# Expert loops written out, and an expert's rows loaded in three parts

### Which function is being tuned?

```python
x = x + _L0_xattn_ref(_layernorm(x, axis=-1), ctx_1024, ctx_1024, fside_BxSxS2_0, mask_BxSxS2_ik1, ...)
x = x + _L0_ffn_ref(_layernorm(x, axis=-1), ...)

# in _L0_ffn_ref
C = int(math.ceil(T * K / E * CF))
probs = jax.nn.softmax(xt @ gate_w + gate_b, axis=-1)
top_w, top_i = jax.lax.top_k(probs, K)
w = top_w / jnp.sum(top_w, axis=-1, keepdims=True)
...
xe = jnp.zeros((E, C, D), x.dtype).at[flat_e, pos_d].add(x_rep, mode='drop')
he = jax.nn.gelu(jnp.einsum('ecd,edf->ecf', xe, w1) + b1[:, None, :], approximate=False)
ye = jnp.einsum('ecf,efd->ecd', he, w2) + b2[:, None, :]
y_flat = ye[flat_e, jnp.minimum(pos, C - 1)] * valid[:, None].astype(x.dtype)
y = (y_flat.reshape(T, K, D) * w[..., None]).sum(axis=1)
```

### Which lines change?

The loops over experts of TensorE, ScalarE, VectorE and GpSimd become Python loops over 32 experts, so that every expert's instructions stand in the program; so does SyncE's. Registers that held the number of the expert become constants. The transposing load of 1280 rows becomes three, of rows 0 to 511, 512 to 1023 and 1024 to 1279, each with a semaphore of its own. Each waits only until the group of the expert before that read the same part of `xT` has gone through the up-projection, and TensorE waits ahead of each group for that group's part. The load of the words no longer waits for the up-projection; for expert 0 it comes after the first part of the rows.

```diff
--- before.py
+++ after.py
@@ -53,6 +53,7 @@
 MASK_SCALE = 32768.0
 MASK_HI, MASK_LO = 30512.0, 5.578125
 GROUPS = [(0, 512), (512, 512), (1024, CAP - 1024)]
+ROW_GROUPS = [(0, 512), (512, 512), (1024, ROWS - 1024)]
 UNITS = TT * DC
 FILL_PARTS, FILL_STEP = 4, 3
 FIRST, LAST, LAG = 8, NB - 2, 7
@@ -288,7 +289,7 @@
 
         words_loaded, w1_loaded, w2_loaded = sem("words_loaded"), sem("w1_loaded"), sem("w2_loaded")
         w1h_done, w1l_done, w2h_done, w2l_done = sem("w1h_done"), sem("w1l_done"), sem("w2h_done"), sem("w2l_done")
-        xT_loaded, toki_done = sem("xT_loaded"), sem("toki_done")
+        xT_loaded, toki_done = [sem(f"xT_loaded{g}") for g in range(len(GROUPS))], sem("toki_done")
         ew_done, eww_done, b2x_done, b1e_done = sem("ew_done"), sem("eww_done"), sem("b2x_done"), sem("b1e_done")
         b2_loaded, z_done = sem("b2_loaded"), sem("z_done")
         up_done, gelu_done, h_hi_done, h_lo_done = sem("up_done"), sem("gelu_done"), sem("h_hi_done"), sem("h_lo_done")
@@ -404,23 +405,28 @@
                 sp.wait_ge(scattered[par], 16 * TT * K * NB // 2)
                 sp.wait_ge(x1_stored[par], 16 * NB // 2)
 
-            def load_expert(e):
+            def load_rows(e, g):
+                s0, n = ROW_GROUPS[g]
                 if after(e):
-                    sp.wait_ge(w1l_done, e)
-                    sp.dma_start(w1st[:, :, :], w1_d[e]).then_inc(w1_loaded, 16)
-                    sp.wait_ge(w2l_done, e)
-                    sp.wait_ge(eww_done, e)
-                    sp.dma_start(w2st[:, :, :], w2_d[e]).then_inc(w2_loaded, 16)
-                    sp.dma_start(b2in[:, :], b2_d[e]).then_inc(b2_loaded, 16)
-                    sp.wait_ge(up_done, len(GROUPS) * FC * e)
+                    sp.wait_ge(up_done, (len(GROUPS) * (e - 1) + g + 1) * FC)
+                sp.dma_start_transpose(out=xT[:, :, s0:s0 + n], in_=rows_d[e][s0:s0 + n, 0:2 * D]).then_inc(xT_loaded[g], 16)
+
+            for e in range(E):
+                if e == 0:
+                    load_rows(0, 0)
+                    sp.dma_start(words[:, :, :], words_d[0][:, :, D:RW]).then_inc(words_loaded, 16)
+                    load_rows(0, 1)
+                    load_rows(0, 2)
+                    continue
+                sp.wait_ge(w1l_done, e)
+                sp.dma_start(w1st[:, :, :], w1_d[e]).then_inc(w1_loaded, 16)
+                sp.wait_ge(w2l_done, e)
+                sp.wait_ge(eww_done, e)
+                sp.dma_start(w2st[:, :, :], w2_d[e]).then_inc(w2_loaded, 16)
+                sp.dma_start(b2in[:, :], b2_d[e]).then_inc(b2_loaded, 16)
                 sp.dma_start(words[:, :, :], words_d[e][:, :, D:RW]).then_inc(words_loaded, 16)
-
-                sp.dma_start_transpose(out=xT[:, :, :], in_=rows_d[e][:, 0:2 * D]).then_inc(xT_loaded, 16)
-
-            load_expert(0)
-            load_expert(1)
-            with sp.Fori(2, E) as e:
-                load_expert(e)
+                for g in range(len(GROUPS)):
+                    load_rows(e, g)
             for i in range(NY):
                 sp.wait_ge(added[i], 16 * (NST // NY) * E)
 
@@ -549,11 +555,8 @@
                 for j in range(NST):
                     add_tile(e, par, j)
 
-            one_expert(0, 0)
-            one_expert(1, 1)
-            with pool.Fori(1, E // 2) as pair:
-                for par in range(2):
-                    one_expert(2 * pair + par, par)
+            for e in range(E):
+                one_expert(e, e % 2)
 
 
         @block.scalar
@@ -745,13 +748,8 @@
 
             high_w1(0, 0)
             high_w2(0, 0)
-            one_expert(0, 0, True)
-            one_expert(1, 1, True)
-            with act.Fori(1, E // 2 - 1) as pair:
-                for par in range(2):
-                    one_expert(2 * pair + par, par, True)
-            one_expert(E - 2, 0, True)
-            one_expert(E - 1, 1, False)
+            for e in range(E):
+                one_expert(e, e % 2, e + 1 < E)
 
 
         @block.tensor
@@ -942,7 +940,7 @@
                 s0, n = GROUPS[g]
                 if g == 0:
                     pe.wait_ge(w1l_done, e + 1)
-                    pe.wait_ge(xT_loaded, 16 * (e + 1))
+                pe.wait_ge(xT_loaded[g], 16 * (e + 1))
                 for f in range(FC):
                     m = (len(GROUPS) * e + g) * FC + f
                     if after(m - 1):
@@ -979,11 +977,8 @@
                 for j in range(4, NST):
                     down(e, par, j)
 
-            one_expert(0, 0)
-            one_expert(1, 1)
-            with pe.Fori(1, E // 2) as pair:
-                for par in range(2):
-                    one_expert(2 * pair + par, par)
+            for e in range(E):
+                one_expert(e, e % 2)
 
 
         @block.vector
@@ -1232,7 +1227,7 @@
             def split_w1(e, par):
                 dve.wait_ge(w1h_done, e + 1)
                 dve.scalar_tensor_tensor(w1_lo[:, par, :, :], w1st[:, :, :], WS, w1_hi[:, par, :, :], ALU.mult, ALU.subtract).then_inc(w1l_done, 1)
-                dve.tensor_scalar(b1e[:, par, :], b1T[:, bass.ds(e, 1), :].rearrange("p a f -> p (a f)"), 1.0, None, ALU.mult).then_inc(b1e_done, 1)
+                dve.tensor_scalar(b1e[:, par, :], b1T[:, e, :], 1.0, None, ALU.mult).then_inc(b1e_done, 1)
 
             def split_w2(e, par):
                 dve.wait_ge(b2_loaded, 16 * (e + 1))
@@ -1247,7 +1242,7 @@
                     for i in range(NY):
                         dve.wait_ge(added[i], 16 * (NST // NY) * (e - 1))
                 dve.tensor_copy(toki[:, par, :], words[:, :, 0]).then_inc(toki_done, 1)
-                dve.tensor_scalar(ew[:, 0, :], words[:, :, 3], cst[:, bass.ds(e + C_E, 1)], 1.0 / WS, ALU.is_equal, ALU.mult).then_inc(ew_done, 1)
+                dve.tensor_scalar(ew[:, 0, :], words[:, :, 3], cst[:, C_E + e:C_E + e + 1], 1.0 / WS, ALU.is_equal, ALU.mult).then_inc(ew_done, 1)
                 dve.wait_ge(ew_done, 3 * e + 1)
                 dve.tensor_tensor(ew[:, 1, :], ew[:, 0, :], words[:, :, 2], ALU.mult).then_inc(ew_done, 1)
                 dve.tensor_scalar(ew[:, 2, :], words[:, :, 1], 1.0 / WS, None, ALU.mult).then_inc(ew_done, 1)
@@ -1298,13 +1293,8 @@
             split_w1(0, 0)
             split_w2(0, 0)
             weights_of_rows(0, 0)
-            one_expert(0, 0, True)
-            one_expert(1, 1, True)
-            with dve.Fori(1, E // 2 - 1) as pair:
-                for par in range(2):
-                    one_expert(2 * pair + par, par, True)
-            one_expert(E - 2, 0, True)
-            one_expert(E - 1, 1, False)
+            for e in range(E):
+                one_expert(e, e % 2, e + 1 < E)
 
 
 NAMES = {"x": "x", "ctx": "ctx_1024", "gp": "fside_BxSxS2_0", "mask": "mask_BxSxS2_ik1",
```

### What did one profiled run look like?

One profiled execution on the slowest core, in us unless ns is written; L12 is line 12 of the kernel. 1 busy time (PEld: TensorE's weight loads), 2 busy tenths in 40 slices (PEclk: granted clock), 3 DMA queues, 4 the chain that ended last, 5 costly groups with the idle time before them and its releaser, 6 DMA issues.

```text
span 3214.9 us, 81552 instructions
## 1 busy us (share of the span) xinstructions
PE 2799.9 (87%) x27075; PEld 2110.7 (66%) x27075; DVE 2335.3 (73%) x6070; ACT 1834.5 (57%) x4549; POOL 1648.3 (51%) x1995
## 2 busy tenths in 40 slices
PE   4678788887887788867999999999999999999998
PEld 3566666666666666655676667676767676667666
DVE  4789999999999999975656565656565665556554
ACT  4678888888888888853444343434443444444443
POOL 3467777777777777763333334242423333333333
PEclk8899999999999999988999999999999999999999
DMA  8852222222222222214353535253534444353533
GB/s 285 294 175 79 74 76 81 72 71 70 74 74 67 65 65 71 70 44 113 66 117 66 116 62 120 61 104 79 103 79 87 96 87 96 68 115 68 115 66 44
DMA packets 427555, 300.26 MB, mean 93 GB/s; under 512 B 265814, under 2 KB 366456, under 8 KB 427364
## 3 DMA queue, kind: packets, MB, share of 16 engines
q1 hardware_dynamic: 347412, 186.24, 22.1%
q0 software_dynamic: 57856, 67.23, 12.0%
q10 hardware_dynamic: 22096, 43.91, 3.7%
HBM read 122.40 MB, written 135.04 MB: 80 GB/s over the span
## 4 chain that ended last, share of the span: by engine, by line
PE 56%; DVE 18%; issue 11%; ACT 5%; POOL 5%; SPq 2%; DMA 1%; DVEq 1%; ACTq 0%; POOLq 0%
PE ps_s L761 9%; PE ps_s L762 8%; PE ps_s L763 8%; PE ps_t L763 5%; PE ps_t L761 5%; PE ps_t L762 5%; DVE sb_pT_lo L1057 4%; PE ps_s L790 3%; PE ps_v L763 2%; PE ps_v L761 2%; PE ps_v L762 2%; ACT sb_xn L688 2%; SPq L397 2%; PE ps_t L802 2%; DVE sb_den L1039 2%
## 5 line engine op out<-in xcount | busy, mean ns | idle before, releaser
L539 POOL TENSOR_TENSOR sb_spare<-sb_spare 1x1 f32<-1x1 f32 x320 | 178.8, 559 | 1050.9 <-ACT sb_y L718 1050.8
L708 ACT ACTIVATE sb_g<-ps_s,sb_b1e 128x512 f32<-128x512 f32 (+1 forms) x768 | 458.7, 602 | 433.2 <-PE ps_s L763 427.3
L761 PE MATMUL ps_s<-sb_xT,sb_w_hi 128*128 128x512 f16 (+1 forms) x1536 | 528.5, 344 | 77.7 <-issue 48.1
L576 ACT ACTIVATE sb_ex<-ps_s,sb_mn 128x77 f32<-128x77 f32 x2048 | 468.8, 339 | 138.3 <-DVE sb_mn L1029 136.8
L540 POOL DMA_INDIRECT out_x<-sb_y,sb_toki x320 | 500.9, 1565 | 60.8 <-issue 60.8
L762 PE MATMUL ps_s<-sb_xT,sb_w_hi 128*128 128x512 f16 (+1 forms) x1536 | 525.4, 342 | 0.0
L763 PE MATMUL ps_s<-sb_xT,sb_w_lo 128*128 128x512 f16 (+1 forms) x1536 | 524.5, 341 | 0.0
L718 ACT ACTIVATE sb_y<-sb_z,sb_eww 128x256 f32<-128x256 f32 x320 | 162.5, 508 | 589.9 <-DVE sb_z L1274 589.9
L1263 DVE TENSOR_TENSOR sb_h_lo<-sb_g,sb_h_hi 128x512 f16<-128x512 f32 (+1 forms) x768 | 450.6, 587 | 26.4
L1261 DVE CAST sb_h_hi<-sb_g 128x512 f16<-128x512 f32 (+1 forms) x768 | 289.4, 377 | 222.3 <-ACT sb_g L708 166.4
L763 PE MATMUL ps_t<-sb_w_hi,sb_h_lo 128*128 128x256 f16 x1536 | 418.7, 273 | 0.0
(11 more groups left out here) (190 smaller groups left out, 7911.8 us busy)
## 6 DMA issues: line engine op xcount, KB each, us to landing
slot_table<-sb_h_lo ACTq DMA_DIRECT2D x20, 2080.0 KB, 10.6
sb_w1st<-in_w SPq DMA_DIRECT2D x32, 1024.0 KB
sb_w2st<-in_w SPq DMA_DIRECT2D x32, 1024.0 KB
sb_xin<-in_x SPq DMA_DIRECT2D x64, 256.0 KB
sb_res<-in_x SPq DMA_DIRECT2D x64, 256.0 KB, 3.2
out_x<-sb_x SPq DMA_DIRECT2D x64, 256.0 KB, 2.3
sb_kblk<-sb_kc SPq DMA_DIRECT2D x512, 9.6 KB
out_x<-sb_y,sb_toki POOLq DMA_INDIRECT x320, 3.9
```

The costliest lines, as they stand in the source:

```text
L576: ins = act.activation(ex[:, j % 2, SK * h:SK * h + SK], ps_s[:, h // HB, SK * (h % HB):SK * (h % HB) + SK], ACT.Exp, bias=mn[:, j % 2, h: ...
L708: act.activation(g32[:, f % 2, 0:n], up_bank(f)[:, 0:n], ACT.Gelu, bias=b1e[:, par, f:f + 1], scale=1.0 / WS).then_inc(gelu_done, 1)
L761: pe.matmul(o, a_hi, b_hi, start=first, stop=False, skip_group_check=skip)
```

### How long did it take before?

| | before |
|---|---|
| median of 3 runs, us | 3217.02 (3216.7 to 3220.77) |
| span of the profiled execution, us | 3214.9 |
| TensorE (PE) busy | 2799.9 us, 87% |
| VectorE (DVE) busy | 2335.3 us, 73% |
| ScalarE (ACT) busy | 1834.5 us, 57% |
| GpSimd (POOL) busy | 1648.3 us, 51% |
| first load of an expert's rows issued | 1459.94 us |

### Did it help?

The edit saved 2.3% of the run time.

The kernel after takes 3142.76 us (median of 4 runs, 3142.33 to 3143.08) against 3216.86 us before (3215.15 to 3220.77, 4 runs). The ratio is 0.9767, 95% interval 0.9753 to 0.9781: 74.1 us less. The forecast was 3142 us.

A forecast was written before the change was run, and what follows sets the result against it. The prediction took TensorE to set the pace in the expert stage, almost all matmuls. From 3217 us it took 71 us for the jumps back and 3.5 us for the split load: 3142 us, range 3132 to 3158.

The forecast's parts named there:

- TensorE's jumps back: Expert stage, loop over pairs of experts: 14 jumps back, removed by writing the loop out, 71 us less, all on the path.
- The prediction's price: Per jump back of TensorE in the expert stage: 3.44 us of idle plus 1.6 us of slower matmuls.
- The clock: First eight matmuls after each idle take 0.43 us or more in place of 0.22: 1.6 us more per jump.
- The split load: Expert 0's rows: TensorE waits for the first 512 of 1280 only, load ahead of the words; about 3.5 us less, once.
- The rival: Straight-line fetches compete with weights and scatters; TensorE stalls some 2.5 us in each of 32 experts: 3222 us; chance of slower 0.03.

### Why was the prediction right?

**The main cause: TensorE's jumps back.** The loop over pairs of experts jumped back 14 times, and each jump left TensorE without instructions. With TensorE's loop alone written out, and every other loop and the whole load as before, the kernel took 3145.2 us against 3217.8 us: 72.6 us of the 74.1 us of the whole change. In the page, 48.1 us of idle ended by "issue" went to nothing, and the up-projection's matmuls were busy for 1554.8 us in place of 1578.4 us. The two make 71.7 us. The prediction said 71 us.

**Per jump, not per pair or per instruction.** Four experts per turn, so 6 jumps in place of 14, took 3176.3 us: 41.6 us less for 8 jumps, 5.2 us each. The prediction's price was 3.44 us of idle and 1.6 us of slow matmuls, 5.0 us together.

**What the jump waits for.** The prediction named the jump and left open what it waits for. It waits for code. The instruction queue moved 161 packets of 16.4 KB with 14 jumps, 137 with 6 and 119 with none: three more per jump. At each of the 14 jumps one such packet, which takes about 1 us, started 0.4 to 1.1 us after TensorE's work had ended, and the next matmul came 1.7 to 1.9 us after it had landed. The Trainium skill, "Runtime: NRT & Kernel Launch", section "Instruction fetch mechanics", says that instructions stream by DMA in blocks of 16 KiB, prefetched strictly in sequence, and that a taken branch to a block that is no longer held must fetch it first. The trace agrees, with 2.64 MB / 161 = 16.4 KB a packet and with the long idles only where the loop turns.

**Half of the price was not the jump's own.** The prediction treated 3.44 us as the price of a jump. It is the price of a jump while a 1 MB load of weights fills the DMA engines, issued at 2001.5 us, 2.3 us ahead of the jump. With that load, and the 128 KB of biases that follow it on SyncE's queue, moved behind the next expert's first up-projection group, and the 14 jumps and 161 packets as before, the kernel took 3182.2 us: 35.6 us less. The packet of code took no less time than before (1.2 us in the mean, 1.0 us before), but it now started 0.4 to 1.1 us ahead of the end of TensorE's work in place of after it, and the idles were 2.1 us in the mean in place of 3.44 us. The time from its landing to the next matmul stayed at 1.7 to 1.9 us. This changes nothing in the sum, since writing the loop out removes both halves.

**The clock.** The prediction added 1.6 us per jump for matmuls at the lower clock. Behind an idle of 3.5 us seven matmuls took 0.43 us each or more, about twice the 0.22 us of the rest, and the granted clock over these 3.5 us was 0.56: TensorE ran at 1.2 GHz, not 2.4 GHz. The prediction counted eight such matmuls, but the eighth took 0.23 us; its 1.6 us, taken from the start of the first to the end of the eighth, are right all the same. They hold about 0.17 us that have nothing to do with the clock, since the first matmul behind an idle took 0.39 us at the full clock too. The slow stretch came behind 13 of the 14 jumps, about 1.5 us each, and not behind the first, though its idle was 3.35 us. With the weights moved it came behind three of 14. So an idle of 3.2 to 3.9 us nearly always brought the slow clock with it and one of 1.8 to 2.7 us seldom, and the prediction was right to add it as a second cost of the same idle.

**The split load.** Predicted: 3.5 us less, once, at the first expert. From issue to landing the rows that TensorE needs took 4.46 us in place of 7.18 us, and the words no longer went ahead with 0.43 us: 3.15 us by the trace, so the term was 0.4 us too large. TensorE's wait for these rows fell by as much, from 19.1 to 15.9 us. Alone, the split is not resolved in the device time: 3216.5 us against 3217.8 us, ratio 0.9998 (0.9988 to 1.0007), where the wait was 3.0 us shorter and the expert stage of the profiled execution 5.0 us longer, mostly in slow matmuls behind the jumps. Where TensorE has no jumps, it shows better. The whole change took 3142.33 to 3143.08 us, and the kernel with TensorE's loop alone written out 3143.33 to 3145.65 us: 2.5 us less between the medians, four runs each, and the two do not overlap. That step holds the split and the other engines' loops written out together; no run parts them.

**Why the sum came so near.** 71 + 3.5 = 74.5 us was forecast and 74.1 us measured. In the profiles, writing out TensorE's loop took 70.0 us off the expert stage, from its first matmul to the end (1747.6 us before, 1677.6 us then): 48.1 us of idles, some 19.5 us at the lower clock, and 14 times 0.17 us of longer first matmuls. So both terms were right within about 1 us. That the total was met to 0.4 us is luck beyond that: the two sets of runs of the kernel before have medians of 3216.9 and 3217.8 us, and 2.6 us of the difference between the profiled spans before and after arose ahead of the expert stage, which the change leaves alone.

**The rival.** The way to a slower kernel was that straight-line code would have to be fetched for all engines all the time and TensorE would stall for it in every expert. The fetching is real: from 1700 to 3100 us TensorE's queue moved 81 packets in the kernel after, three per expert, and the other engines' queue moved 67 packets of 8.2 KB over the whole kernel in place of 30. The stall is not: TensorE has no wait by "issue" in the whole expert stage, and its only waits from 1600 to 3140 us are 31 short ones for an accumulator bank, 9.8 us in all. For TensorE straight-line code even takes fewer fetches, 119 packets against 161.

### What carries over to other kernels?

Look for idles of the pacing engine that are ended by "issue" and recur as often as a loop turns; count them, and add the slow-clock matmuls behind each. The packets of the instruction queue tell whether code is what the engine waits for: compare their number with and without the loop, and the start of one with the end of the engine's work. Writing out the loop of that one engine gave nearly all of the gain here, 72.6 of 74.1 us. Where a loop must stay, fewer and longer turns helped in proportion (41.6 us for 8 of 14 jumps), and so did keeping a large DMA load away from the moment of the jump, which gave half of the gain here by one more wait.

### What did the runs show that was not expected?

A single extra wait on SyncE, which only delays loads that were early anyway, made the kernel 35.6 us faster (3182.2 against 3217.8 us) with all loops in place. A load that no engine waits for can still hold up the pacing engine, through its code.

In the attention stage TensorE loops too, over pairs of batches, and its jumps, some 26 in 1100 us, fetch next to nothing. The instruction queues of the kernel before, over 1100 us of that stage (200 to 1300 us) and over 1400 us of the expert stage (1700 to 3100 us):

```profile
q8 instruction: 5, 0.08, 0.0%
q14 instruction: 5, 0.04, 0.0%
```

```profile
q8 instruction: 115, 1.88, 0.5%
```

TensorE's waits in the same 1100 us hold 0.2 us by "issue". That body has some 460 matmuls (11980 in 1100 us, at 21 us a batch), the pair of experts 768. That the shorter body stays in reach of its jump is the likely reading; no run changed the body's length alone to show it.
